# Two elementwise subtractions of a transformer block move from GpSimd to VectorE

**Profile.** The page is one execution under the profiler, slowest core; times in us unless marked ns, Lnnn a source line. Parts: engine busy times, 40 slices in busy tenths (PEclk is TensorE's granted clock), DMA queues, the critical chain, the costliest instruction groups (busy, mean ns, idle before and its releaser), DMA issues.

```text
span 944.5 us, 16867 instructions
## 1 busy us (share of the span) xinstructions
PE 784.2 (83%) x5158; PEld 581.4 (62%) x5158; DVE 629.1 (67%) x2360; ACT 537.6 (57%) x973; POOL 475.3 (50%) x489
## 2 busy tenths in 40 slices
PE   4599988999989628991458999999999999999996
PEld 2466756666666425660236776677767677777774
DVE  3668989889965823554665677876777776765532
ACT  1465745645553223430224798777788777777652
POOL 3754466665462461006564576676666665522222
PEclk9598979989997558996555999999999999999998
DMA  9800000000000003321002221222222122222220
GB/s 286 249 13 12 7 19 23 23 28 13 6 6 3 4 6 138 131 85 32 12 5 52 50 56 28 38 56 51 56 56 45 22 55 49 56 56 55 56 55 12
DMA packets 54017, 47.33 MB, mean 50 GB/s; under 512 B 19218, under 2 KB 49466, under 8 KB 53546
## 3 DMA queue, kind: packets, MB, share of 16 engines
q1 hardware_dynamic: 44922, 38.95, 16.2%
q0 software_dynamic: 7200, 5.16, 2.3%
q10 hardware_dynamic: 1808, 2.17, 0.7%
HBM read 34.26 MB, written 15.71 MB: 53 GB/s over the span
## 4 chain that ended last, share of the span: by engine, by line
PE 56%; DVE 18%; issue 12%; ACT 10%; another core or an unknown queue 2%; POOL 1%; DMA 1%; DVEq 0%; ACTq 0%; POOLq 0%
PE psum L501 9%; PE psum L979 8%; PE psum L980 6%; ACT scratch L586 4%; PE psum L1052 3%; PE psum L950 3%; PE psum L969 3%; PE psum L1169 2%; PE psum L476 2%; DVE stats L1353 2%; PE psum L1042 2%; PE psum L1043 2%; PE psum L985 1%; PE psum L962 1%
## 5 line engine op out<-in xcount | busy, mean ns | idle before, releaser
L586 ACT ACTIVATE scratch<-psum,fb 128x584 f32<-128x584 f32 x256 | 177.6, 744 | 93.7 <-PE psum L980 92.6
L979 PE MATMUL psum<-xs,fw_hi 128*128 128x292 f32 (+1 forms) x512 | 152.6, 322 | 19.7 <-ACT scratch L586 19.2
L402 POOL TENSOR_TENSOR prob<-prob,scratch 128x292 f32<-128x292 f32 x112 | 85.3, 761 | 147.1 <-DVE scratch L833 142.7
L501 PE MATMUL psum<-scratch,w_fw 128*64 128x256 f32 (+1 forms) x1024 | 145.3, 411 | 0.1
L980 PE MATMUL psum<-xs,fw_lo 128*128 128x292 f32 (+1 forms) x512 | 134.5, 290 | 0.0
L979 PEld LDWEIGHTS psum<-xs,fw_hi 128*128 128x128 f32 x512 | 97.3, 190 | 43.1 <-ACT scratch L586 24.4
L362 POOL DMA_INDIRECT uu<-expert_out,slot_i x80 | 84.0, 1050 | 62.7 <-DVE H L633 43.6
L833 DVE SCALAR_TENSOR_TENSOR scratch<-psum,w_fb,X 128x292 f32<-128x292 f32 x112 | 57.9, 517 | 79.0 <-PE psum L501 79.0
L501 PEld LDWEIGHTS psum<-scratch,w_fw 128*64 128x64 f32 x1024 | 92.8, 140 | 25.5 <-DVE scratch L833 4.4
L980 PEld LDWEIGHTS psum<-xs,fw_lo 128*128 128x128 f32 x512 | 97.9, 191 | 0.0
L905 POOL DMA_INDIRECT slots_buf<-hl,slot_i x80 | 80.2, 1002 | 26.1 <-issue 23.5
(11 more groups left out here) (290 smaller groups left out, 1890.2 us busy)
## 6 DMA issues: line engine op xcount, KB each, us to landing
X<-share_buf SPq DMA_DIRECT2D x16, 584.0 KB
X<-share_buf SPq DMA_DIRECT2D x16, 512.0 KB
slots_buf<-zeros SPq DMA_DIRECT2D x8, 704.0 KB
X<-slots_buf SPq DMA_DIRECT2D x8, 704.0 KB, 4.3
expert_out<-X SPq DMA_DIRECT2D x8, 352.0 KB, 2.5
out<-H SPq DMA_DIRECT2D x16, 128.0 KB
X<-in_patches ACTq DMA_DIRECT2D x1, 1728.0 KB
slots_buf<-hl,slot_i POOLq DMA_INDIRECT x80
```

What stands on the lines that cost most here:

```text
L402: pool.tensor_tensor(total[b % 2], total[b % 2], part[m % PARTS], ALU.add).then_inc(sem("summed"), 1)
L501: last = pe.matmul(bank(6 + n % 2)[h * D:(h + 1) * D, 0:z], w["fw2"][:, e * J + j, :], hid[(J * n + j) % (J * UNITS)][:, h, 0:z], start=(j ...
L586: act.activation(hid[(J * n + j) % (J * UNITS)], both(2 + 2 * j), ACT.Gelu, bias=fb1[:, e * J + j:e * J + j + 1]).then_inc(sem("gelu"), 1)
L979: pe.matmul(dst, parts[0][:, cols], rhs, start=True, stop=False)
```

**Timings so far.**

| | before |
|---|---|
| median of 3 runs | 943.75 us (942.07 to 949.3) |
| profiled execution, its span | 946.47 us, 944.5 us |
| busy in the span: TensorE, VectorE, ScalarE, GpSimd | 784.2, 629.1, 537.6, 475.3 us |
| busy in 190 to 230 us (first stage): TensorE, VectorE, ScalarE, GpSimd | 37.92, 35.52, 21.91, 27.06 of 40 us |
| share of the chain that ended last: TensorE, VectorE, GpSimd | 56%, 18%, 1% |

**Computes.**

```python
h = concatenate([patch_embed(x), table[x_txt] + positions], axis=1)   # 16 x 548 x 64
h = h + relu_attention_block(layernorm(h))  # norm 1; q, k, v; relu(q k) v; residual (norm 2's input); FFN; final norm
h = h + moe_top1(layernorm(h))              # norm 3; gate; 8 experts with a capacity
h = h + linear_attention(layernorm(h))      # 16 heads of 4
h = h + moe_top2(layernorm(h))              # 8 experts, all computed
```

**Patch.**

`low1` and `low3` leave GpSimd's list and go into VectorE's, at 84 and 252, each with the same wait, the same operands and the same semaphore as before. In VectorE's list `low1` of a sequence then stands straight ahead of the next sequence's `norm1b`, and `low3` straight behind the next sequence's `norm3a`.

```diff
-        POOL_ONE = ((-5, "gather_a"), (3.75, "gather_b"), (67.75, "low1"), (109.75, "offset"), (240.25, "low3"), (331.25, "scatter_a"),
+        POOL_ONE = ((-5, "gather_a"), (3.75, "gather_b"), (109.75, "offset"), (331.25, "scatter_a"),
...
-        DVE_ONE = ((34.75, "norm1a"), (52.75, "norm1b"), (98, "q_low"), (113.5, "k_low"), (116.75, "vals"), (159, "resid"), (166.25, "low2"),
+        DVE_ONE = ((84, "low1"), (252, "low3"), (34.75, "norm1a"), (52.75, "norm1b"), (98, "q_low"), (113.5, "k_low"), (116.75, "vals"), (159, "resid"), (166.25, "low2"),
...
-            def low1(b):
-                pool.wait_ge(sem("high1"), b + 1)
-                h = hl1[b % 2]
-                pool.tensor_tensor(h[:, :, D:2 * D].bitcast(F32R), xt[:], h[:, :, 0:D], ALU.subtract).then_inc(sem("low1"), 1)
-
-            def low3(b):
-                pool.wait_ge(sem("high3"), b + 1)
-                h = hl3[b % 4]
-                pool.tensor_tensor(h[:, :, D:2 * D].bitcast(F32R), xt3[:], h[:, :, 0:D], ALU.subtract).then_inc(sem("low3"), 1)
...
+            def low1(b):
+                dve.wait_ge(sem("high1"), b + 1)
+                h = hl1[b % 2]
+                dve.tensor_tensor(h[:, :, D:2 * D].bitcast(F32R), xt[:], h[:, :, 0:D], ALU.subtract).then_inc(sem("low1"), 1)
+
+            def low3(b):
+                dve.wait_ge(sem("high3"), b + 1)
+                h = hl3[b % 4]
+                dve.tensor_tensor(h[:, :, D:2 * D].bitcast(F32R), xt3[:], h[:, :, 0:D], ALU.subtract).then_inc(sem("low3"), 1)
```

More of the change, by code:

```diff
@@ L933, in low_w @@
                 pool.tensor_tensor(split["ew1"][1][:], ew1, split["ew1"][0][:].bitcast(F32), ALU.subtract).then_inc(sem("low_w"), 1)
-            table = dict(gather_a=gather_a, gather_b=gather_b, low1=low1, offset=offset, scatter_a=scatter_a, scatter_b=scatter_b, low3=low3, low_w=low_w)
+            table = dict(gather_a=gather_a, gather_b=gather_b, offset=offset, scatter_a=scatter_a, scatter_b=scatter_b, low_w=low_w)
             for name, b in in_order(POOL_ONE, ONE, SQUEEZE_ONE, POOL_ONCE):
@@ L1595, in place @@
                 st.close()
-            table = dict(resid=resid, q_low=q_low, low2=low2, norm1a=norm1a, norm2a=norm2a, gate=gate, norm3b=norm3b, k_low=k_low, vals=vals, norm1b=norm1b, norm2b=norm2b,
+            table = dict(resid=resid, q_low=q_low, low1=low1, low2=low2, low3=low3, norm1a=norm1a, norm2a=norm2a, gate=gate, norm3b=norm3b, k_low=k_low, vals=vals, norm1b=norm1b, norm2b=norm2b,
                          place=place, norm3a=norm3a, late_weights=late_weights, moe_gains=moe_gains)
```

**Predicted.** TensorE and VectorE were taken as nearly full in the first stage, with VectorE deciding; its 0 to +0.5 us per element, only partly reaching the end, with fill and drain gave -4 to +7 us, likeliest about 0: 943.5 us, 80% range 933 to 954.

**After the run.** The kernel now needs 4.5% more time.

The changed kernel takes 986.93 us (median of 10 runs, 981.46 to 990.81) against 944.45 us of the kernel before beside it: ratio 1.0446, 95% interval 1.0416 to 1.0475. It is 42 us slower. The forecast was 943.5 us, within 933 to 954.

The account below looks back on a forecast made before the run.

Parts of the forecast that it names:

- its sum: First stage, VectorE: subtractions added less stall removed, 0 to +0.5 us per element, only a part reaching the end.
- One microsecond per element was to be added: First stage, VectorE: two added subtractions of 128x320, about 1.0 us per element, 16.5 us over 16 elements.
- About 0.5 to 1.0 us of stall per element was to be given back: VectorE's L1463 and L1464, stalled under GpSimd's offset and third low part: at least half of 1.0 us goes, perhaps all.
- the 0 to 8 foretold: VectorE's net cost over the whole execution, from 0 to +0.5 us per element.
- The lower end of the forecast sum, -4 us: Fast end of the forecast's total change, -4 to +7 us, likeliest about 0.
- 0.7 us in the fill: TensorE's wait for the first low part: VectorE would do it after the next element's statistics, some 0.7 us later.
- some 0.4 us back in the drain: Third low part in the drain: 0.87 us on GpSimd, about 0.5 on VectorE, a small gain.
- GpSimd has room: First stage: GpSimd busy only 27.1 of 40 us, so what the change does to VectorE decides.
- an earlier offset could only help: GpSimd, no longer waiting for ScalarE's first high part, runs the offset earlier, perhaps under the statistics; then all stall goes.
- The rival that was foretold: Low parts reach TensorE's transposes late: 0.7 us per element, 11 us, 955 us; slower by over 1% given 0.19.

**Why the prediction was wrong.**

The prediction said no change, 943.5 us, because VectorE was thought to decide and its sum came to about nothing. The kernel takes 986.93 us against 944.45 (ratio 1.0446, interval 1.0416 to 1.0475).

**The main cause is GpSimd's timetable.** With the change as it is, but GpSimd made to run two useless subtractions of the old size behind the old waits, the kernel took 954.44 us: 32.5 of the 42 us are due to GpSimd having lost its two subtractions and their waits. With the waits alone put back, without arithmetic, it took 965.93 us, so some 21 us hang on the stops and 11.5 us on the 0.9 us that each subtraction took. Why the arithmetic matters beside the stop isn't shown.

**How it costs.** Before, GpSimd stopped each round for ScalarE's high part of the first norm (58.5 us in 200), which tied the scatters to a fixed point of TensorE's round. After, it stops for VectorE's statistics ahead of the gathers (71.3 us), and runs gathers, scatters and offset in one row through the first scores. TensorE's signals reach the others late while such a row runs: in the changed kernel 56 of 105 updates whose matmul ended inside a row came over 0.4 us late, and 17 of 191 others. In the round of 145 us the scores ended at 145.01, ScalarE's relu of them began at 148.33, and TensorE, whose score buffer the relu frees, stood idle for 3.14 us; before, in such a round, the relu followed after 0.7 us, though scatters were running there too. So it isn't enough that the awaited signal falls into a row: how long it is held there decides, and what sets that isn't shown. TensorE's wait there is 20.3 us in eleven times, where it was 2.5 in five, and the granted clock of the 40 us stretches from 110 to 230 us was 0.80, 0.77 and 0.83, where it was 0.87, 0.96 and 0.87. Over the whole execution TensorE was busy 26.6 us longer for the same matmuls and idle 13.7 us longer. That nearly the same loss came through another wait (22.4 us ahead of the feed-forward's product) when the first low part alone was moved, with 983.28 us, fits this: which signal is hit depends on where the row falls. In the trace the clock was 1.00 up to the idle 3.14 us and 0.50 behind it until 158 us, and a product of 256 columns took 0.41 us instead of 0.28. This agrees with the Trainium skill, TensorE: Matmul & The Clock Gate, Part 1 (The HAM clock gate): "the default state is throttled, and activity releases the throttle".

**What VectorE pays: right as to the engine, not what decides.** One microsecond per element was to be added, and the two operations take 0.56 and 0.46 us. About 0.5 to 1.0 us of stall per element was to be given back. The added operations took 15.8 us in all and VectorE's busy time rose by 3.0, inside the 0 to 8 foretold, so some 12.8 us came back, 0.8 per element. They came only in part from where they were looked for: three operations that stalled or came to stall (the two scalings and a subtraction of the second norm) took together 982 + 1016 + 450 ns before and 492 + 723 + 826 ns after, 0.41 us less; the rest came from others. Two spare subtractions on VectorE, with GpSimd left as it was, cost 8 us (954.22 against 946.12), with VectorE 12.1 us busier. The lower end of the forecast sum, -4 us, follows from none of its terms, which were 0 to 8 us on VectorE, 0.7 us in the fill and some 0.4 us back in the drain.

**The step that failed: "GpSimd has room", and an earlier offset could only help.** The busy share (27.1 of 40 us) was read as slack that may be shifted freely. It says how much GpSimd works, and nothing of where its transfers stand against TensorE's chain. The prediction looked for what the change removes on GpSimd as work; what counted was the order and the timing that the waits and the subtractions had given its transfers. The sum had no term for this, and it measured 32.5 us. Nor did the offset move under the statistics: it still stood behind five scatters (152.40 us, after the row that began at 141.14).

**The rival that was foretold wasn't it either.** Low parts that come late to TensorE's transposes would have given 955 us. But low parts from VectorE with GpSimd's old timetable gave 954.44 us, and low parts from GpSimd with as much work on VectorE gave 954.22: the lateness costs nothing that shows in the time (ratios to the kernel before of 1.0041 to 1.0173 and 1.0053 to 1.0121). In the changed kernel TensorE had no wait for the moved low parts from 60 to 310 us. In the fill the wait was 0.7 us longer (8.5 for 7.8), as foretold. In the drain, where a small gain was foretold, TensorE waited 8.0 us in three times for the third low part, and the last three elements took 31.3 us instead of 29.4, as they did with the third low part moved alone: a loss of some 2 us.

**What stays open.** How GpSimd's transfers hold up TensorE's signals isn't shown by any run, nor why one awaited signal is held 0.7 us and another 3.3. The scatters aren't needed for it: without the first stage's scatters the kernel took 942.05 us and the sum of the late signals fell from 142 to 54 us, yet inside the rows of gathers 27 of 60 were still late. Its clock stayed at 0.76 to 0.80 as long as gathers ran, and rose to 0.96 and 0.98 when GpSimd had no transfers left; what kept it low isn't shown. That run also gives the experts zeros, so only the 33.7 us by which its first stage ended sooner are to be counted.

**What to carry to other kernels.**

Before work is moved off an engine that has room, ask what its waits hold in place: a wait that seems to cost nothing may hold a row of transfers at a point of the round where it delays little that the bounding engine depends on. Read not only the busy shares, but also the stop that opens each round of the off-path engine, and where the row behind it will land once the stop is gone. To separate work from order, leave the wait or a useless operation of the same size in the old place: here that one kernel (954.44 us, with VectorE's longer list and GpSimd's old timetable) told GpSimd's timetable from VectorE's load.

**What the hardware showed that was not expected.**

In these traces TensorE's completion signals come late and in bunches while GpSimd issues indirect transfers. In one round of the kernel after, the two halves of a score tile end at 144.74 and 145.01 us by the rows, and the next update of their semaphore is at 148.31; the gate's product, ended at 144.39, is signalled at 148.26. In the kernel before there is about as much of this (131 us roughly summed over 60 to 300 us, 142 after, 187 in the fast kernel with spare work on GpSimd). So the sum of the delays doesn't foretell the time; which signal is delayed, and for how long, counts. GpSimd's own signals weren't late, nor were ScalarE's and VectorE's where the record of a semaphore is complete (0.01 us at most, before and after).

The clock stayed low without the scatters although TensorE was busy 37 of each 40 us: waits of at most 1.5 us before the scores, recurring each round, went with 0.76 to 0.80 from 110 to 230 us. In the kernel before TensorE was busy 35 to 38 of 40 us in the same stretches, at 0.87 to 0.96.

In the kernel before, a scaling on VectorE took 2.26 us from 211.30 under two GpSimd operations of 0.90 and 0.89 us, where 0.49 is undisturbed. After the change one (L1454) still took 1.61 us from 152.05, under the offset at 152.40. That one engine waits for the other agrees with the Trainium skill, Trainium Architecture — The Big Picture, What this means for kernel authors, by which only these two engines contend, for a pair of ports held as an exclusive lock; that no others contend, these rows don't show.
